# Stacking the split keys and queries of the first batch with selection matmuls in a decoder layer

**Trace summary.** How to read it: one execution, slowest core, us unless ns; L and a number is a source line. 1 busy time by engine, 2 the same in 40 slices (tenths; PEclk the granted TensorE clock), 3 DMA queues, 4 the chain that set the end, 5 groups by cost and what they waited for, 6 DMA issues and landing times. The chain is left out here.

```text
span 996.5 us, 16350 instructions
## 1 busy us (share of the span) xinstructions
PE 756.4 (76%) x4590; PEld 516.2 (52%) x4590; DVE 687.9 (69%) x3925; ACT 471.0 (47%) x922; POOL 311.6 (31%) x302
## 2 busy tenths in 40 slices
PE   3077494278888887698979877598878788869897
PEld 2013232134566455474757446374666456658686
DVE  4071499668985898279966878378986897797300
ACT  2006163128534763248424744248634864644553
POOL 5000113102332425132432315233332315424443
PEclk8559578558998998798988978798999999979999
DMA  5950102510010005300020004400020001000000
GB/s 101 146 202 8 24 3 45 83 19 8 1 22 4 7 23 74 52 2 13 1 24 2 7 24 56 69 2 12 1 24 2 8 1 25 1 6 1 0 6 6
DMA packets 31523, 27.78 MB, mean 28 GB/s; under 512 B 2195, under 2 KB 30791, under 8 KB 31047
## 3 DMA queue, kind: packets, MB, share of 16 engines
q1 hardware_dynamic: 25815, 15.69, 9.7%
q10 hardware_dynamic: 5616, 11.02, 5.9%
HBM read 10.59 MB, written 1.05 MB: 12 GB/s over the span
## 5 line engine op out<-in xcount | busy, mean ns | idle before, releaser
L1003 POOL TENSOR_TENSOR hh<-xe_mem 128x512 f32<-128x512 f32 x128 | 162.6, 1271 | 341.2 <-ACT xe_mem L757 329.1
L1071 DVE TENSOR_REDUCE nmax<-bank 128x1 f32<-128x512 f32 x256 | 166.2, 685 | 135.2 <-PE bank L612 134.6
L1126 DVE MATCH_REPLACE8 Sc<-top_next,Sc 128x77 f32<-128x77 f32 x768 | 161.0, 224 | 0.0
L612 PE MATMUL bank<-KS,QS 96*128 96x512 bf16 x256 | 114.0, 481 | 59.9 <-DMA QS<-kq_p 53.2
L757 ACT ACTIVATE xe_mem<-bank 128x512 f32<-128x512 f32 x128 | 76.3, 596 | 167.9 <-PE bank L736 158.8
L736 PE MATMUL bank<-x2T,w_sb 128*128 128x256 f32 x512 | 143.5, 405 | 4.2 <-issue 2.8
L742 PE MATMUL bank<-hh,w_sb 128*128 128x256 f32 x512 | 138.5, 394 | 9.6 <-POOL hh L1003 9.6
L736 PE MATMUL bank<-xeT,w_sb 128*128 128x256 f32 x512 | 140.4, 399 | 0.0
L825 ACT ACTIVATE pool_mem<-bank 128x512 f32<-128x512 f32 x192 | 106.4, 634 | 31.8 <-PE bank L628 25.5
L736 PEld LDWEIGHTS bank<-x2T,w_sb 128*128 128x128 f32 x512 | 101.7, 204 | 28.0 <-issue 6.7
L1131 DVE MAX8 top_next<-Sc 128x8 f32<-128x77 f32 x768 | 116.2, 224 | 0.0
(11 more groups left out here) (129 smaller groups left out, 959.2 us busy)
## 6 DMA issues: line engine op xcount, KB each, us to landing
w_sb<-in_w ACTq DMA_DIRECT2D x3, 2048.0 KB, 26.4
KS<-kq_p SPq DMA_DIRECT2D x36, 128.0 KB
QS<-kq_p ACTq DMA_DIRECT2D x36, 128.0 KB
pool_mem<-qc_p SPq DMA_DIRECT2D x72, 64.0 KB
pool_mem<-in_x SPq DMA_DIRECT2D x4, 256.0 KB, 2.8
pool_mem<-in_pe SPq DMA_DIRECT2D x4, 256.0 KB, 3.3
xu<-in_x SPq DMA_DIRECT2D x8, 128.0 KB, 4.4
out<-yT SPq DMA_DIRECT2D x8, 128.0 KB, 1.9
```

Of the source, the lines that this page charges most:

```text
L612: mm(bank_in_turn(place, name, x, i)[:, :], QS[0:KR, head(g, j), q0:q0 + P], KS[0:KR, head(g, j), :], start=True, stop=True).then_inc(s["s ...
L1003: tt(hh[:, i % 2, :], sg[:, i % 2, :], h3s[:, i % 2, :], ALU.mult).then_inc(s["hidden_done"], 1)
L1071: v.tensor_reduce(nmax[:, g, j, t:t + 1], ring[place % RING][:, :], AX.X, ALU.max, negate=True).then_inc(s["maxed"], 1)
L1126: v.match_replace(tile, top, tile, TAKEN).then_inc(s["select_step"], 1)
```

**Starting point.**

- median of 3 runs: 998.95 us (998.23 to 998.97)
- the profiled execution's own time: 998.33 us
- its span in the trace: 996.5 us
- PE busy: 756.4 us (76%)
- DVE busy: 687.9 us (69%)
- ACT busy: 471.0 us (47%)
- POOL busy: 311.6 us (31%)
- mean granted TensorE clock: 0.858 of full speed

**Task.**

```python
q = (x @ wq + bq).reshape(B, S, H, Hd).transpose(0, 2, 1, 3)
k = (x @ wk + bk).reshape(B, S, H, Hd).transpose(0, 2, 1, 3)
scores = jnp.einsum('bhqd,bhkd->bhqk', q, k) / math.sqrt(Hd)
attn = jax.nn.softmax(scores, axis=-1)
out = jnp.einsum('bhqk,bhkd->bhqd', attn, v)
...
topk_scores, topk_indices = jax.lax.top_k(scores, 32)   # cross-attention, K and V from the context
...
h = jax.nn.silu(xt @ w1[e]) * (xt @ w3[e])               # experts
out = out + comb[:, e:e + 1] * (h @ w2[e])
```

**Modification.** For batch 0 alone, the stacked rows of keys (`KS`) and queries (`QS`) are made on TensorE: 0/1 selection matrices, cut out of the identity, pick a head's 8 rows out of the 128 and put them into blocks of 32 output rows. A head takes three matmuls for the keys and nine for the queries; ACT copies the key rows and DVE the query rows from PSUM to bf16. The first group of four heads is stacked before the first score, the next three groups between the scores 0 to 23. The context step moves from "prep_project" to position 26 of the first unit, and with it the context's 9 transfers and the requests for the expert weights. The rows are laid out in blocks of 32 in all batches; batches 1 to 3 still use transfers. Two memsets of 64 x 4096 words at the start give way to a smaller one and four copies.

```diff
+BLOCK = 32
+def stack_steps(g):
+    return [(name, at(0), 4 * g + j) for j in range(4) for name in ("stack_keys", "stack_queries")]
...
     beside = merge(
+        *([spread(stack_steps(g), [8 * g - 8 + n for n in range(8)]) for g in range(1, G)] if stacked else []),
+        spread([("context", x, 0)] if stacked else [], (26,)),
...
     return ([("prep_turn", at(0), 0), ("prep_project", at(0), 0)]
-            + schedule_self(0, at(0), lag=SHORT_LAG)
+            + stack_steps(0)
+            + schedule_self(0, at(0), lag=SHORT_LAG, stacked=True)
...
 # SP
+            def stack_keys(part):
+                for other in range(PARTS):
+                    r = part * BLOCK + other * HD
+                    sp.dma_start(KS[r:r + HD, :, :], kq_p[:, 0, part, :]).then_inc(s["kq_moved"], 16)
...
+                        if not x.is_unit(0):
+                            for part, ready in enumerate(("kq_hi", "kq_mid", "kq_low")):
+                                sp.wait_ge(s[ready], x.batch(2, 1))
+                                stack_keys(part)
+                    elif name == "context":
+                        sp.wait_ge(s["zeros_ok"], 2)
+                        for part, ready in enumerate(("kc_hi", "kc_mid", "kc_low")):
+                            sp.wait_ge(s[ready], 1)
+                            stack(KcS, kc_p, part, True, "kc_moved")
 # PE
+                    elif name == "stack_keys":
+                        h = head(i // 4, i % 4)
...
+                        dst = bank_in_turn(place, name, x, i)
+                        for part in range(PARTS):
+                            r = part * BLOCK
+                            last = mm(dst[r:r + BLOCK, :], thrice[:, h, :], kq_p[:, 0, part, :], start=True, stop=True)
+                        last.then_inc(s["keys_up"], 1)
+                    elif name == "stack_queries":
...
+                        for part in range(PARTS):
+                            c = 16 - part * HD
+                            for other in range(PARTS):
+                                r = other * BLOCK
+                                last = mm(dst[r:r + BLOCK, :], moved[:, h, c:c + BLOCK], kq_p[:, 1, part, :],
+                                          start=part == 0, stop=part == PARTS - 1)
+                        last.then_inc(s["queries_up"], 1)
                     elif name == "max":
-                        if i == 0:
-                            te.wait_ge(s["kq_moved"], x.batch(2 * NST * 16, 2 * NST * 16))
+                        if x.is_unit(0):
+                            if i % 8 == 0:
+                                te.wait_ge(s["keys_set"], 4 * g + 4)
+                                te.wait_ge(s["queries_set"], 4 * g + 4)
+                        elif i == 0:
+                            ge(te, "kq_moved", x.batch(2 * NST * 16))
...
 # ACT
-                        if x.is_unit(0):
-                            context()
-                            load_experts()
+                    elif name == "context":
+                        context()
+                        load_experts()
+                    elif name == "stack_keys":
+                        act.wait_ge(s["keys_up"], i + 1)
+                        copy(KS[0:KR, head(i // 4, i % 4), :], ring[place % RING][0:KR, :]).then_inc(s["keys_set"], 1)
...
 # DVE
-            link(v.memset(KS[64:P, :, :].bitcast(U32), 0))
+            dve.wait_ge(s["const_in"], 16)
+            dve.wait_ge(s["sel_clear"], 1)
+            by_head = ident[:, :].rearrange("p (d h) -> p h d", h=H)
+            v.tensor_copy(moved[:, :, 16:24], by_head)
+            for n in range(PARTS):
+                last = v.tensor_copy(thrice[:, :, n * HD:(n + 1) * HD], by_head)
+            last.then_inc(s["sel_set"], 1)
...
+                    elif name == "stack_queries":
+                        dve.wait_ge(s["queries_up"], i + 1)
+                        v.tensor_copy(QS[0:KR, head(i // 4, i % 4), :], ring[place % RING][0:KR, :]).then_inc(s["queries_set"], 1)
```

More of the change, by code:

```diff
@@ L171, in later @@
     return [place + WEIGHTS_LAG for place in places]
+def stack_steps(g):
+    return [(name, at(0), 4 * g + j) for j in range(4) for name in ("stack_keys", "stack_queries")]
 def schedule_self(par, x=None, tail=None, first=None, select=None, join=None, ffn=None, lag=LAG,
-                  start=False):
+                  start=False, stacked=False):
     before = 1 - par
     beside = merge(
+        *([spread(stack_steps(g), [8 * g - 8 + n for n in range(8)]) for g in range(1, G)] if stacked else []),
+        spread([("context", x, 0)] if stacked else [], (26,)),
         spread(experts(ffn, NEXP - len(EXPERT_FRONT[before]), NEXP), EXPERT_FRONT[before]),
@@ L286 @@
     "prep_turn": ("xpT_done", lambda x, i: x.batch(1, 1)),
+    "context": ("kc_full", lambda x, i: 1),
 }
 RING_READ = {
+    "stack_keys": (1, "keys_set", lambda x, i, n: i + 1),
+    "stack_queries": (1, "queries_set", lambda x, i, n: i + 1),
     "max": (1, "maxed", lambda x, i, n: x.nth(i, MT)),
@@ L391, in decoder_program @@
         kc_p = Sc[:, 0, 20:26, :].rearrange("p a b -> p (a b)").bitcast(BF16).rearrange("p (a n) -> p a n", a=PARTS)
+        select_mem = Sc[:, 1, 0:15, :].rearrange("p a b -> p (a b)").bitcast(BF16)
+        thrice = select_mem[:, 0:H * BLOCK].rearrange("p (h r) -> p h r", h=H)
+        moved = select_mem[:, H * BLOCK:H * BLOCK + H * 48].rearrange("p (h r) -> p h r", h=H)
         top_first = sb("top_first_sb", [P, MT, 8])
@@ L418, in decoder_program @@
         s = {n: ctx.enter_context(nc.semaphore(n)) for n in """
-            const_in w_attn w_ffn ctx_in pe_in xs_in xu_in0 xu_in1 identb_ok ones_ok zeros_ok queries_clear
+            sel_clear sel_set keys_up queries_up keys_set queries_set const_in w_attn w_ffn ctx_in pe_in xs_in xu_in0 xu_in1 identb_ok ones_ok zeros_ok
             ctx_turned ctxT_ok kc_proj kc_full kc_hi kc_rest kc_mid kc_low kc_moved vc_proj vc_done
@@ L580, in walk @@
                     if name in MISC_READ:
-                        if misc_last == "context":
-                            te.wait_ge(s["kc_full"], 1)
-                        elif misc_last:
+                        if misc_last:
                             read, value = MISC_READ[misc_last[0]]
@@ L603, in walk @@
                         last.then_inc(s["v_proj"], 1)
-                        if x.is_unit(0):
-                            context()
-                            misc_last = "context"
+                    elif name == "context":
+                        context()
+                    elif name == "stack_keys":
+                        h = head(i // 4, i % 4)
+                        if i == 0:
+                            te.wait_ge(s["sel_set"], 1)
+                            te.wait_ge(s["kq_hi"], 1)
+                            te.wait_ge(s["kq_mid"], 1)
+                            te.wait_ge(s["kq_low"], 1)
+                        dst = bank_in_turn(place, name, x, i)
[4 more added lines that the diff above has]
+                    elif name == "stack_queries":
+                        h = head(i // 4, i % 4)
+                        if i == 0:
+                            te.wait_ge(s["kq_hi"], 2)
+                            te.wait_ge(s["kq_mid"], 2)
+                            te.wait_ge(s["kq_low"], 2)
+                        dst = bank_in_turn(place, name, x, i)
+                        for part in range(PARTS):
[5 more added lines that the diff above has]
+                        last.then_inc(s["queries_up"], 1)
@@ L611, in walk @@
+                        if x.is_unit(0) and i == 0:
+                            te.wait_ge(s["zeros_ok"], 1)
                         q0 = x.par * U + t * P
@@ L768, in stack_queries @@
                 for other in range(PARTS):
-                    r = (other * PARTS + part) * HD
+                    r = other * BLOCK + part * HD
                     act.dma_start(QS[r:r + HD, :, :], kq_p[:, 1, part, :]).then_inc(s["kq_moved"], 16)
@@ L794, in walk @@
                             if w == 0:
-                                ge(act, "kq_moved", x.batch(2 * NST * 16))
+                                ge(act, "kq_moved", x.batch(2 * NST * 16, -2 * NST * 16))
+                                if not x.is_unit(0):
+                                    act.wait_ge(s["keys_up"], H)
+                                    act.wait_ge(s["queries_up"], H)
                             copy(kq_p[:, w, 0, :], kq_f[:, w, :]).then_inc(s["kq_hi"], 1)
[L798 to L801, removed]
+                        if not x.is_unit(0):
+                            act.wait_ge(s["kq_hi"], x.batch(2, 2))
+                            stack_queries(0)
                         for w in range(2):
@@ L804, in walk @@
                             copy(kq_p[:, w, 1, :], kq_r[:, w, :]).then_inc(s["kq_mid"], 1)
[L805 to L810, removed]
-                            load_experts()
+                        if not x.is_unit(0):
```

(26 more changed lines are left out.)

**Effect.** The kernel now needs 0.59% more time.

The changed kernel takes 1005.36 us (median of 4 runs, 1003.44 to 1006.12) against 998.59 us of the kernel before beside it: a ratio of 1.0059, 95% interval 1.0033 to 1.0085. It is slower, by 0.6%. Its profiled execution took 1005.76 us, with a span of 1004.0 us.

A forecast was written before the change was run, and what follows sets the result against it. Transfers were taken to bound the start. First exponential 5 us earlier (first score 24 us earlier, part paid back), plus 2 to 3 us from a clock raised sooner: 998.95 less 8 is 991 us, between 980 and 1,003.

The forecast's parts named there:

- The first score 24 us earlier: Start of the kernel: batch 0's stacking leaves the transfers, so the first score runs at about 26 us, not 49.90.
- The cost of stacking between the scores: Between scores 0 and 23: stacking twelve heads takes 2.6 us per head on TensorE at half clock, 31 us in all.
- the context with the loads' requests: Before the first exponential: the context, no longer hidden, adds 4 us and issuing the expert loads some 4 us.
- the 67 that I summed: First exponential: 26 + 31 + 2 + 8 = 67 us, 5 us earlier than 71.99.
- I expect a short wait only, since these transfers now start ahead of the weights: Middle of the first unit: second-half maxima queue behind nine context transfers, but wait only shortly as those start before the weights.
- this very loss, with 1,008 us: Rival case: slow context transfers stall the exponentials in the middle; kernel ends near 1,008 us; slower had chance 0.16.
- the row of 39.52 us: Profile of the kernel before: nine context transfers took 39.52 us to issue beside the weights; a repeat would stall the exponentials.
- Later batches keep their transfers, so the gain is carried to the end: After the start: later batches still use transfers, so the 8 us gained stays, 998.95 to 991 us.

**Why the prediction was wrong.**

I forecast 991 us, between 980 and 1,003, and faster with a chance of 0.76. It became 1005.36, and 1005.0 when it was measured again.

**The first score 24 us earlier: right.** I wrote about 26 us; it came at 24.22 instead of 49.90, so 25.7 us were gained.

**The cost of stacking between the scores: right in kind, too dear.** I took 2.6 us per head, with TensorE at half clock as the slower side. While the clock was granted in full, a head took 1.73 us on TensorE and 1.79 on VectorE (two maxima and one query copy), so the two were nearly even; where the clock had fallen, at 43 to 46 us, one took 3.0. The twelve heads took 26.3 us together (from the first score at 24.22 to score 24 at 50.47) and not 31, and the context with the loads' requests 7.6 and not 10. The first exponential came at 58.1 us instead of the 67 that I summed, and instead of 72.0 in the kernel before.

**"I expect a short wait only, since these transfers now start ahead of the weights": this is the step that failed.** The context transfers did start first, at 53.99 us, the weights at about 55.7. That lead of 1.7 us was worth little: the nine transfers still took 17.85 us to issue beside the 6 MB of weights, the maxima of the second half, ready at 64.8 us, left at 71.88, and TensorE waited 13.09 us for them, against 0.68 in the kernel before. From 72 to 80 us the granted clock was at half speed. Unit 0 ended at 92.83 us against 92.76 before: 11.8 of the 25.7 us had gone by the first exponential, less than the 19 that I had allowed, and the other 13.9 were lost after it. The main cause of the slower kernel is the weights' traffic, which the change moved from a stretch where TensorE waited for its stacked rows anyway, until 49.90 us, to one where a transfer of 12 KB stands between two halves of the work. With the weights alone requested early, at about 8 us, the wait was 4.59 us, unit 0 ended at 82.88, and the kernel took 990.39 us against 999.06 of the kernel before. That this is nearly the forecast time is luck: the first exponential came 13.7 us earlier than before (58.32) and not 5, and the wait that I put at almost nothing took part of it back. With the maxima put ahead of the context transfers and the weights left in place, the wait was still 9.29 us and the time 998.69. I had named this very loss, with 1,008 us, and priced its chance at 0.16; the row of 39.52 us for the same nine transfers beside the same weights, in the kernel before, should have weighed more than the order of their starts.

**"Later batches keep their transfers, so the gain is carried to the end": it held with the weights early; the loss after unit 0 stays open.** With the weights early, unit 0 ended 9.9 us earlier than in the kernel before, the rest of the span took 904.5 us against 903.7, and the median was 8.7 us better. With the maxima first, unit 0 ended 4.6 us earlier and the rest took 904.8, but that execution lies 4 us under its median, which was no better than the kernel before. The changed kernel needed 7.4 us more after unit 0 in its first profile (911.2 against 903.7) and 2.4 more in its second (906.2). The later batches keep their transfers but write other rows, in blocks of 32. With the old row order put back and all else changed, batch 1's cross-attention scores stood as soon after unit 0 as before (112.9 us against 112.4; 116.3 with the new rows), but the kernel took 1003.72 us against 1005.0, which is not resolved; and with the weights early the new rows were there too, and the rest took only 0.8 us more. The row layout alone, put into the kernel before, cost 0.55% (interval 0.20 to 0.89%); in its trace more than half of that arose by the end of unit 0, with a later stacking of batch 0 (first score at 54.17 us instead of 49.90), which the changed kernel does not do with transfers. So the loss of the early gain is shown and its cause is shown; why the kernel ends some 5 us slower and not even is at most in part the layout, and stays open. Single executions of the changed kernel lie between 999 and 1010 us, and a profile is one of them.

**What to carry to other kernels.**

When a wait at the start is removed, look at what was hidden under it: work that ran inside that wait (here the transfer of 6 MB of weights) must find another place where nothing small and urgent needs the same transfer engines. Ask of each bulk transfer which small transfer will be issued within its time, not which one is issued first. The better place for the weights here was earlier, from 9 to 25 us, where the changed kernel's transfer engines stand almost idle from 12 us on; asking for them there turned a ratio of 1.0059 (1.0055 when measured again) into one of 0.9899.

**What the runs showed of the hardware.**

- A transfer of 12 KB with its own queue empty took 10.9 us from the maxima being ready to their use, beside bulk traffic at 420 to 438 GB/s on another queue until 72 us; I had expected about 3. Its 24 packets took 4.7 us, and 0.25 on idle transfer engines.
- The same transfer engines, at busy shares of 0.55 to 0.66, moved 54 to 105 GB/s when they stacked rows and queries of batch 1 (stretches of 4 us of the changed kernel and of the one with the weights early), and up to 430 GB/s when they moved weights (shares near 1.0): per busy share the stacking moves between a fifth and two fifths as much (54 over 0.56 is 96, 105 over 0.58 is 181, against 430).
- Writing the same number of rows into blocks of 32 and not densely came with a first score 4.3 us later where batch 0 is stacked beside the weights (54.17 against 49.90, one trace of each). Why was not tried.
- Nine column-tiled matmuls of 512 columns on three tiles took 0.83 us at full clock and 1.47 at half. The Trainium skill, "TensorEngine Tiling (Array Packing)", section "Key Properties", says that different tiles can run in parallel; three key matmuls on three tiles took 0.40 us in the trace, and one score matmul of 512 columns alone 0.39, which agrees.
